# Attention normalised one slot later, with low halves of two key chunks moved from VectorE to GpSimd

**Profiler page.** One profiled execution on the slowest core, in us unless ns is written; L12 is line 12 of the kernel. 1 busy time (PEld: TensorE's weight loads), 2 busy tenths in 40 slices (PEclk: granted clock), 3 DMA queues, 4 the chain that ended last, 5 costly groups with the idle time before them and its releaser, 6 DMA issues.

```text
span 300.5 us, 4754 instructions; the slowest of 8 cores (298.6 to 300.5 us)
## 1 busy us (share of the span) xinstructions
PE 280.6 (93%) x1823; PEld 232.3 (77%) x1825; DVE 244.5 (81%) x351; ACT 192.9 (64%) x270; POOL 54.4 (18%) x38
## 2 busy tenths in 40 slices
PE   8798999999988999898888998999999999999994
PEld 8786888888857877776765664788788898988993
DVE  2696898764678999988989868899989998987922
ACT  1424956768847747856867765477677887866510
POOL 0092082033101110844852000000000000000000
PEclk9999999999999999999997999999999999999999
DMA  6989359583964031049059999946999999990002
GB/s 161 304 289 355 113 160 301 183 261 111 224 232 140 2 85 57 1 130 254 3 149 294 333 296 316 343 148 209 309 336 311 366 341 299 355 308 7 0 2 70
DMA packets 16662, 61.29 MB, mean 204 GB/s; under 512 B 1440, under 2 KB 6240, under 8 KB 12544
## 3 DMA queue, kind: packets, MB, share of 16 engines
q1 hardware_dynamic: 16640, 60.99, 64.0%
HBM read 60.46 MB, written 0.52 MB: 203 GB/s over the span
## 4 chain that ended last, share of the span: by engine, by line
PE 63%; DVE 24%; DMA 4%; issue 3%; POOL 3%; ACT 1%; SPq 1%; ACTq 0%; DVEq 0%
PE bank L508 31%; PE bank L822 11%; PE bank L547 8%; DMA base_raw<-watt 4%; PE bank L578 3%; POOL k_rot L1136 3%; DVE pT_lo L1290 2%; DVE ext_lo L1168 2%; PE bank L627 2%; PE bank L588 2%; DVE base_lo L1176 2%; DVE k_rot L1252 1%; DVE bank L1259 1%; DVE base_lo L1168 1%; DVE neg_max L1285 1%
## 5 line engine op out<-in xcount | busy, mean ns | idle before, releaser
L1168 DVE TENSOR_TENSOR ext_lo<-ext_raw,w_hi 128x2048 fp32r<-128x2048 f32 (+2 forms) x19 | 42.5, 2242 | 5.4 <-ACT w_hi L894 5.2
L894 ACT ACTIVATE w_hi<-base_raw 128x2048 fp32r<-128x2048 f32 (+1 forms) x20 | 38.3, 1922 | 12.4 <-DMA base_raw<-watt 6.4
L1168 DVE TENSOR_TENSOR base_lo<-base_raw,w_hi 128x2048 fp32r<-128x2048 f32 (+1 forms) x18 | 41.1, 2292 | 4.9 <-ACT w_hi L894 4.5
L894 ACT ACTIVATE w_hi<-ext_raw 128x2048 fp32r<-128x2048 f32 (+2 forms) x19 | 35.7, 1879 | 6.7 <-PE bank L789 3.7
L956 ACT ACTIVATE prob<-bank,neg_max 128x512 f32<-128x512 f32 x32 | 22.1, 691 | 14.7 <-DVE neg_max L1285 14.7
L508 PE MATMUL bank<-w_hi,x3T_hi 128*128 128x512 f32 (+1 forms) x88 | 24.0, 394 | 0.3 <-ACT x3T_hi L1063 0.3
L508 PE MATMUL bank<-w_hi,xT_hi 128*128 128x512 f32 x80 | 22.0, 397 | 1.7 <-DVE w_hi L1366 1.7
L508 PE MATMUL bank<-w_hi,x3T_lo 128*128 128x512 f32 (+1 forms) x88 | 23.4, 388 | 0.0
L1290 DVE SCALAR_TENSOR_TENSOR pT_lo<-bank,pT_hi 128x512 f16<-128x512 f32 x32 | 21.7, 682 | 2.1 <-ACT pT_hi L962 2.0
L1285 DVE TENSOR_REDUCE neg_max<-bank 128x1 f32<-128x512 f32 x32 | 21.2, 682 | 2.6 <-PE bank L578 2.6
L962 ACT ACTIVATE pT_hi<-bank 128x512 f16<-128x512 f32 x32 | 19.1, 598 | 6.3 <-PE bank L588 6.0
(11 more groups left out here) (190 smaller groups left out, 624.4 us busy)
## 6 DMA issues: line engine op xcount, KB each, us to landing
base_raw<-watt SPq DMA_DIRECT2D x12, 1024.0 KB, 9.8
ext_raw<-wgu SPq DMA_DIRECT2D x12, 1024.0 KB, 10.8
base_raw<-wgu SPq DMA_DIRECT2D x8, 1024.0 KB, 11.7
ext_raw<-wdown SPq DMA_DIRECT2D x7, 1040.0 KB, 11.4
base_raw<-wdown SPq DMA_DIRECT2D x4, 1040.0 KB, 12.1
c_raw<-ctx SPq DMA_DIRECT2D x8, 512.0 KB, 7.9
base_raw<-watt SPq DMA_DIRECT2D x8, 512.0 KB, 8.3
gb_raw<-gu_b SPq DMA_DIRECT2D x5, 384.0 KB, 9.3
```

Source lines behind the costliest of these rows:

```text
L894: nc.scalar.activation(w_hi[:, c % NW, 0:width(c)], raw(c)[:, 0:width(c)], ACT.Copy).then_inc(w_hi_made, 1)
L1168: nc.vector.tensor_tensor(low(c)[:, 0:n], raw(c)[:, 0:n], w_hi[:, c % NW, 0:n].bitcast(F32), ALU.subtract).then_inc(low_made["V"], 1)
```

**Old kernel.**

- time, median of 3 runs: 302.55 us (301.84 to 315.32)
- the profiled execution: its time, its span on core 0: 302.31 us, 300.5 us
- spans of the 8 cores: 298.6 to 300.5 us
- busy over the span: PE, DVE, ACT, POOL: 280.6, 244.5, 192.9, 54.4 us
- PE busy in 76 to 89, 89 to 117, 117 to 129 us: 11.55 of 13, 26.65 of 28, 10.39 of 12 us
- PE busy in 129 to 151, 151 to 161, 161 to 182 us: 19.88 of 22, 7.79 of 10, 20.10 of 21 us
- DVE busy in 117 to 129, 129 to 151, 151 to 161 us: 11.54, 18.97, 8.92 us
- granted PE clock in 151 to 161, 161 to 182 us; elsewhere in 76 to 182: 0.94, 0.95; 1.00

**Computes.**

```python
def _L0_attn_ref(hidden_states, Wq, Wk, Wv, Wo):
    ...
    q = q * cos + _rotate_half(q) * sin
    k = k * cos + _rotate_half(k) * sin
    scores = jnp.einsum('bhqd,bhkd->bhqk', q, k) / np.sqrt(HEAD_DIM).astype(np.float32)
    attn = jax.nn.softmax(scores, axis=-1)
    out = jnp.einsum('bhqk,bhkd->bhqd', attn, v)
    out = out.transpose(0, 2, 1, 3).reshape(b, s, HIDDEN)
    return out @ Wo.T
...
x = x + _L0_attn_ref(_layernorm(x, axis=-1), L0_attn_Wq, L0_attn_Wk, L0_attn_Wv, L0_attn_Wo)
x = x + _L0_xattn_ref(_layernorm(x, axis=-1), ctx_4096, ...)   # quantised product
x = x + _L0_ffn_ref(_layernorm(x, axis=-1), ...)               # gated FFN with LoRA terms
```

**Patch.**

- The reciprocal and the normalisation of group g (`attn_norm`) move from slot 4g+13, where they stood directly behind the sums and in the slot before the scores, to slot 4g+14, behind `prob_low` and `attn_low`; those of groups 6 and 7 stay in slots 37 and 41.
- `prob_low` (pT_lo) now stands ahead of `attn_low` (aT_lo) within a slot.
- The sums of group 5 move to the start of slot 33.
- The low halves of chunks 10 and 11 (keys) are made by POOL, in quarters behind the sines of groups 1 and 2, and no longer by DVE in slots 8 to 22. Those of chunk 9 move from slot 4 to slots 5 and 6, where they stand behind kT_lo.
- Output products of groups 2 and 3 for the first half, and the first residual, are one to two slots earlier on PE. High quarters of one FFN chunk move from slots 32 and 33 to 34, low quarters of three by a slot or less.

```diff
-LOW = ["G" if c < 2 or O0 <= c < NATT else "V" for c in range(NCH)]
+LOW = ["G" if c < 2 or O0 - 2 <= c < NATT else "V" for c in range(NCH)]
...
 SUM_LAG = 13
+NORM_SLOT = [HG * g + SUM_LAG + 1 for g in range(6)] + [37, 41]
 TURN_SLOT = [HG * g + 17 for g in range(6)] + [39, 42]
 HIGH_SLOT = {O0 - 2: (4, 5, 6, 7), O0 - 1: (8, 9, 10, 11), O0: (16, 17, 18, 19), O0 + 1: (20, 21, 22, 23), O0 + 2: (24, 25, 26, 27),
-             O0 + 3: (28, 29, 30, 31), O0 + 4: (32, 32, 33, 33), O0 + 5: (36, 36, 37, 37), O0 + 6: (39, 39, 40, 40)}
-LOW_SLOT = {9: (4, 4, 4, 4), 10: (8, 10, 12, 14), 11: (16, 18, 20, 22), NATT: (34, 35, 36, 37),
-            NATT + 1: (38, 39, 40, 40), NATT + 2: (42, 43)}
-OUT_SLOT = [[32, 33, 34, 35, 37, 39, 42], [35, 36, 37, 38, 39, 40, 41]]
-RESIDUAL_SLOT = [36, 38]
+             O0 + 3: (28, 29, 30, 31), O0 + 4: (34, 34, 34, 34), O0 + 5: (36, 36, 37, 37), O0 + 6: (39, 39, 40, 40)}
+LOW_SLOT = {9: (5, 5, 6, 6), NATT: (35, 36, 37, 38),
+            NATT + 1: (39, 40, 40, 41), NATT + 2: (42, 43)}
+OUT_SLOT = [[32, 33, 33, 34, 37, 39, 42], [35, 36, 37, 38, 39, 40, 41]]
+RESIDUAL_SLOT = [34, 38]
 COLUMN_SLOT = 42
 KEY_SLOTS = QUARTERS * NG
+EARLY_SUMS = 33
...
             for g in range(NG):
                 keys_sine(g)
+                if 1 <= g <= 2:
+                    split_low_quarters(O0 - 3 + g)
                 if g >= KCH:
                     split_low_quarters(O0 + g - KCH)
...
             def attn_norm(g):
 
                 heads = slice(HG * g, HG * (g + 1))
+                nc.vector.reciprocal(rinv[:, heads], sums[:, heads]).then_inc(rinv_made, 1)
                 dve.wait_ge(o_summed, g + 1)
                 dve.wait_ge(rinv_made, g + 1)
...
             def attention_slot(i):
 
                 group = at_slot(i, SUM_LAG)
+                if i == EARLY_SUMS:
+                    attn_sums(group)
+                if 0 <= i - TURN_LAG - 1 < NH:
+                    prob_low(i - TURN_LAG - 1)
                 if turned_group(i - 1) is not None:
                     attn_low(turned_group(i - 1))
-                if 0 <= i - TURN_LAG - 1 < NH:
-                    prob_low(i - TURN_LAG - 1)
...
-                if group is not None:
-                    heads = slice(HG * group, HG * (group + 1))
-                    nc.vector.reciprocal(rinv[:, heads], sums[:, heads]).then_inc(rinv_made, 1)
+                if group is not None and i != EARLY_SUMS:
                     attn_sums(group)
-                    attn_norm(group)
+                if i in NORM_SLOT:
+                    attn_norm(NORM_SLOT.index(i))
```

More of the change, by code:

```diff
@@ L712, in _ @@
                         add_residual(h)
-                    if i in OUT_SLOT[h]:
-                        output_product(OUT_SLOT[h].index(i), h)
+                    for g in range(NG - 1):
+                        if i == OUT_SLOT[h][g]:
+                            output_product(g, h)
                 if turned_group(i) is not None:
```

**Forecast.** PE's short in-order waits in attention, nearly all for DVE, were taken to lie on the chain. First scores -1.4, later scores -3.2, tail -1.0 give -5.6 us; less 0.4 for new holds, -5.2 us: 297.3 us, range 294.8 to 300.8.

**Effect.** New time over old: 0.9747, so faster.

The changed kernel takes 294.72 to 295.38 us in four of its seven runs, the kernel before 301.84 to 303.35 us in four of seven in the same comparison; the medians of all seven are 295.38 and 303.35 us. The ratio is 0.9747, with a 95% interval of 0.9727 to 0.9768: 2.5% or about 7.6 us faster.

The account below looks back on a forecast made before the run.

Parts of the forecast that it names:

- the hold: Attention stage: DVE's normalisation is held while GpSimd works, 1.02 us against 0.29 us without GpSimd, ahead of pT_lo.
- The later groups: Scores after the first: moving the normalisation behind pT_lo and handing quarters to GpSimd gives 3.2 of 4.6 us waited.
- new meetings: Slots 10 and 14: new GpSimd runs hold the normalisation there, 0.4 us taken off the gain.
- The first scores: First score of attention: putting four low quarters (2.49 us) behind kT_lo removes PE's idle time, -1.4 us.
- The tail: Last attention slots: early sums release attend (1.1 us), a product and the residual fill a PE wait; 1.0 us counted.
- The discount: Tail of attention: only 1.0 us counted, as later slots may then be short of work.
- Slower, the other side: Two new GpSimd chunks (5 us each) delay key sines and hold DVE: 306 us; slower by over 2% had chance 0.04.
- The load of VectorE: Attention stage: eight low quarters of 0.6 us handed from DVE to GpSimd, part of the 3.2 us for later scores.

**Why the prediction was right in direction and short in size.**

The prediction was 297.3 us (294.8 to 300.8); measured were 295.38 us, near the low end of the range, a gain of 7.6 us where 5.2 us had been summed. A gain of over 2%, as it came, had been given a chance of 0.34, and one within 2% 0.62.

**Main cause.** Four times in the attention stage VectorE's normalisation was caught behind a GpSimd instruction, and everything behind it in VectorE's queue waited along, the last operand of the scores too. Before the scores that followed TensorE idled 1.6, 1.1 and 1.1 us, and after the fourth at most 0.6 us. With the normalisation alone put back into its old place the kernel took 301.2 us for 295.4 us, about 6.0 us of a gain of 7.6 us. With it in that place but GpSimd's overlapping quarter held back until it was done, 297.8 us: by the distances between GpSimd's key sines 3.7 us are the hold, 2.4 us the mere place ahead of the scores. These shares are rough as parts of the gain: the parts of the change, undone one at a time, add up to 9.2 us, as the put back normalisation meets a fifth GpSimd run, which the kernel before did not have. The hold was predicted, and it is shown: the normalisation takes 0.29 us alone and mostly 0.9 to 1.4 us when it is held, and then it ends some 0.15 us after GpSimd's instruction does. The Trainium skill, page "SBUF — State Buffer", section "Who interferes with whom", says the same of the form: a VectorE instruction with two SBUF inputs contends with a GpSimd instruction that reads SBUF, one with at most one such input and outside the two-port modes does not. The traces agree: pT_lo, the low half of the exponentials, with one input in PSUM, took 0.67 to 0.69 us beside GpSimd or not.

**The later groups** were counted at 3.2 us of the 4.6 us that TensorE waited for pT_lo, less 0.4 us for new meetings. On core 1, at full clock, they gave 3.94 us. Of the 4.6 us only 3.7 us followed a held normalisation; the first wait, 0.8 us, came before any normalisation, and is still there with 0.95 us. The last three groups gave 3.44 us, down to 10.0 us each from 11.0 and 11.5, and TensorE has 9.9 us of work per group, as had been counted. The other 0.5 us lie in earlier groups, where no normalisation was held. The 0.4 us were wrong: a new GpSimd run was to hold a normalisation in slots 10 and 14, but in slot 10 there is none, and in slot 14 the run was all but over (0.32 us instead of 0.29). One normalisation of the changed kernel, that of group 5, is still held (0.60 us).

**The first scores**: 1.4 us were counted, all of TensorE's wait for kT_lo (the low half of the keys) behind four low quarters of weights. The wait did go, yet the next group came only 0.89 us earlier. The quarters moved from ahead of kT_lo to ahead of the maxima and of the next swap, so 0.5 us of them stayed on the chain. An idle time of TensorE was taken for a length of the chain.

**The tail**, from the last key sine to the statistics behind attention, is the step that failed most: 1.0 us was counted "as later slots may then be short of work", and it gave 2.35 us. The terms themselves were right: the earlier sums gave back the wait of 1.1 us that had been read from the trace (put back alone they cost 1.16 us). With the early output products, the early residual and the moved weight quarters undone too it was 2.13 us, so these make about 1 us together; they were not run alone. The discount had no row under it. Later slots were not short of work: in the changed kernel TensorE waits there for 1.4 us in all, on the same core 3.7 us before. Core 0, which set the time before, lost a further 0.6 us in its tail (27.19 us against 26.55 us on core 1), at a granted clock of 0.94 to 0.95 of full speed there; after the change its clock was 0.999 over the whole span and its tail 24.19 us. That the shorter waits kept the clock up was not tested.

**Slower, the other side**: delayed key sines. GpSimd's two new chunks ended 3 us before the next sine was due, and no distance grew by more than 0.05 us. The price of that case, 1 us for each of four groups, gives 306.5 us, not 306.

**The load of VectorE** was one of the reasons given for the 3.2 us, and it has little weight: eight low quarters put back onto it, 4.8 us of work, with the four others in their old slot, cost 1.08 us, of which 0.88 us is the place of those four ahead of the first kT_lo.

**What to carry to other kernels.**

On an engine that works in order, ask of each instruction what stands behind it, not how long it is: here one of 0.29 us that nobody needed yet cost 1.0 to 1.5 us in each of three groups, and 4.8 us of other work 0.2 us. Where VectorE has an instruction with both inputs in SBUF, place it where no GpSimd instruction runs; an input in PSUM, as pT_lo has, may do as well, but was not tried for it. Cutting GpSimd's work finer helped little in the one cut that was tried: three of four held normalisations still took 0.87 to 0.90 us. Count an idle time as gain only after following what moves into its place, and don't discount a wait that the trace shows without a row that says where it would come back.

**What the runs showed that was not expected.**

- The hold hides as busy time: before the change a held normalisation shows as an instruction of 1.0 to 1.4 us without any idle time before it, so neither VectorE's idle time nor its busy share gives it away; the spread of one instruction's duration (292/644/1416 ns, least, median and most before) does.
- With GpSimd's quarters cut into eighths VectorE got in between two GpSimd instructions, but it came 0.05 us before the end of one and still waited for the next whole instruction: 0.89 us for 1.03 us.
- The hold goes both ways. Before, a low quarter of VectorE beside GpSimd took 0.80 us for 0.68 us, and GpSimd's quarter that started meanwhile 1.73 us for 1.29 us, so its run took 5.45 us for 5.03 us.
